# Chunk products laid out feature-outermost with tree sums, and the first phase's next layer norm moved into the pass before

## The chip, the cores and the metric

The kernel runs on one core of a Trainium2 chip. The metric is the device time of one execution in microseconds (us). The engines are named as in the profile: PE (TensorE), DVE (VectorE), ACT (ScalarE), POOL (GpSimd) and SP (SyncE, which here only issues DMAs).

## The reference

A model of two layers works on an input of 8 sequences of 512 tokens with 256 channels, in float32. Layer 0 is an RWKV-like mixer and a mixture of 16 experts. Layer 1 is a gated delta-rule recurrence, then attention and a mixture of 8 experts. The change touches two places, the mixer of layer 0 and the recurrence of layer 1:

```
# layer 0 mixer, after a layer norm of x (xx is x shifted by one token)
k = (x*mk + xx*(1-mk)) @ Wk.T ;  v, r likewise ;  kv = k * v
state_t = kv_t + decay * state_{t-1}
o_t     = r_t * (time_first * kv_t + state_t)
out     = layernorm(o) @ Wo.T          # then + x, layer norm, shared expert

# layer 1 recurrence, per batch entry and head (16 heads of 16 features)
q, k = rope(l2norm(silu(conv(x @ Wq)))), ...   # l2norm: x * rsqrt(sum(x*x) + 1e-6)
S  = S * exp(g_t)
S += k_t[:, None] * (b_t * (v_t - k_t @ S))[None, :]
o_t = q_t @ S
```

## The kernel before

The tokens are cut into 8 blocks (NBLK) of 64 time steps of all 8 sequences: 512 columns, four tiles of 128 rows. The order of the work is written by hand: each engine has its own instruction list, the lists meet at semaphores, and an engine does its list in order.

**First phase** (`first_layer`, run by `stages`). It is a software pipeline of 10 passes. Pass j does part a1 for block j, part a2 for block j-1 and part b for block j-2; passes 2 to 7 are a loop. Part a1 is: layer norm (`ln_stats` on DVE, `deviations` on ACT, which is a square root, `ln_rows` on DVE), turning to channel-major (`turn` on PE, L1033; `columns` on ACT, L1584), the three mixes on DVE (L2173, L2176), the projections (`mix_project`, PE L1041), the product k*v (DVE L2198), the state as 16 scans (L2202), the time_first term (L2211) and o (L2221, L2222), whose end is `o_ready`. Part a2 is: the mean over channels by a matmul (PE L1062, waits for `o_ready`), centring (DVE L2170), squares (ACT L1605), the variance by a matmul (PE L1074), and the output projection (PE L1104, added at L2154 on DVE). Part b is: the second layer norm (`statsb`, `normb`), its turn, routing logits (L1086) and a shared expert (`shared_hidden` PE L1052, `shared_silu` ACT L1589, `shared_gated` DVE L2150, then PE L1115, whose sum `z_added` ends the pass on DVE).

In the kernel before, DVE's list of a pass starts with `ln_stats(j)`, `ln_rows` of part b and `ln_rows(j)`. PE's list starts with the mean matmul of a2, then the turn of b, then the turn of a1.

**Recurrent phase** (`body`, run by `passes`). It has 11 passes. Pass j projects and convolves block j (`blk`), prepares block j-1 (`prep`, on DVE), runs the chain of 8 chunks of block j-2 (`chain`), and finishes the output of block j-3 (`outp`). There are 8 passes with `prep` (j = 1 to 8); five of them (j = 3 to 7) do all four parts. For the chain, DVE has one short instruction per chunk, G(c) = `kept` (L2097), placed between its other work; PE has `predict` and `update` (L1188 to L1217), ACT has `deltas` and `states` (L1671, L1680, L1684). `prep` is, in DVE's order: `sums` (L1997, sums of squares over the 16 features, of squares that ACT makes at L1724), `decays`, `normal` (L2020 on, after ACT's square root L1736), `gram_k`, `gram_q` for rows 0 to 3 and 4 to 7, `operands`, and two triangular solves (L2084, L2088). The squares need q and k, which SP loads into the tile RX after the solves of the pass before. `gram_k` and `gram_q` both call `products`: within chunks of 8 steps, every step times each earlier step, feature by feature, then a sum over the 16 features. x and y lie in memory as feature, then time: x[d, c, i] has a distance of 64 elements between features and of 1 between steps. `products` writes them as (chunk, pair, feature), so the innermost index of its multiplies runs over features; the sum is one `tensor_reduce` (L2050) over a contiguous innermost axis. Between `gram_q` and the solves stands `input_normal` (L2137 on), which waits for a square root on ACT (L1778); ACT issues that one behind `deltas` of chunk 6.

On PE, G(3) to G(6) alternate with output transposes (L1297), an output projection (L1255) and the convolutions (L1232, L1242).

Of the kernel before, what the change touches and what calls it, by code (L numbers as in the profile page):

```python
# [84 lines left out]
CH = 8  # L85
# [17 lines left out]
def two_layers(nc, a, out, scratch):  # L103
    ctx = ExitStack()
    with ctx:
# [463 lines left out]
        def stages(eng, body):  # L569


            body(0, True, False, False)
            body(1, True, True, False)
            with eng.Fori(2, NBLK) as j:
                body(j, True, True, True)
            body(NBLK, False, True, True)
            body(NBLK + 1, False, False, True)
# [434 lines left out]
        def _(pe):  # L1012
# [554 lines left out]
        def _(act):  # L1567
# [23 lines left out]
            def first_layer(j, a1, a2, b):  # L1591
# [3 lines left out]
                if a1:  # L1595
                    deviations(j, stats0_ready, mv, sd, std0_ready)
                if b:
                    columns(j2, turnedb, 6, lambda h: XFB[:, h, :].rearrange("p (b t) -> p b t", b=B), xTb_ready)
                if a1:
                    act.wait_ge(mixed.sem, mixed.at(j, 0))  # L1600
                    columns(j, turned0, 0, lambda h: XN[:, h, :, 1:TB + 1], xT0_ready)
# [17 lines left out]
                if a2:  # L1619
                    for h in range(KC):  # L1620
                        act.wait_ge(y_scaled.sem, y_scaled.at(j1, h + 1))
                        act.activation(KV2[:, h, :], T1[:, h, :], ACT.Identity, bias=vec0[:, 6, h:h + 1])\
                            .then_inc(y_ready.sem, 1)
                if b:
                    shared_silu(j2, 1)
                    apart(act)
                    act.activation(HN0[:, bass.ds(j2 * NT, NT), :], xnb, ACT.Copy).then_inc(hn_kept.sem, 1)
            stages(act, first_layer)
# [323 lines left out]
        def _(dve):  # L1952
# [80 lines left out]
            def products(x, y, j0, j1, shift, out):  # L2033
# [7 lines left out]
                x4, y4 = (z.rearrange("p d (c i) -> p c i d", i=CH) for z in (x, y))  # L2041
                pr = PR[:, 0:NCH * n * DH].rearrange("p (c n d) -> p c n d", c=NCH, d=DH)
                for j in range(j0, j1):
                    w = CH - j - shift
                    steps.mark(dve.tensor_tensor(  # L2045
                        pr[:, :, offs[j - j0]:offs[j - j0] + w, :], x4[:, :, j + shift:CH, :],
                        y4[:, :, j:j + 1, :].to_broadcast([P, NCH, w, DH]), ALU.mult))
# [111 lines left out]
            def first_layer(j, a1, a2, b):  # L2159
# [5 lines left out]
                if a1:  # L2165
                    ln_rows(j, std0_ready, sd, rs, mv, xn, norm0_ready)
# [27 lines left out]
                if a1:  # L2194
# [11 lines left out]
                    steps.after(steps.n)  # L2206
                if b:
                    shared_gated(j2, 1)
                if a1:
# [3 lines left out]
                    steps.after(steps.n)  # L2213
                if a2:
# [12 lines left out]
                steps.reset()  # L2227
            stages(dve, first_layer)
# [402 lines left out]
```

## Time and profile before

| what | value |
|---|---|
| median of 3 runs | 3317.76 us (3313.53 to 3327.99) |
| the profiled execution, own time | 3325.1 us |
| its span | 3323.4 us |
| busy PE / DVE / ACT over the span | 72% / 47% / 38% |
| mean granted clock of PE | 0.867 of full speed |

Times of the trace count from the start of the span. The first phase lies at about 55 to 440 us, the recurrent phase's preparation at about 860 to 1675 us. A line number such as L2045 is a line of the kernel before. "Idle before" is the time in which the engine had nothing running ahead of the instruction, and the arrow names what ended it.

### The profile page before, as it was taken

How to read it: one execution, taken by the hardware profiler on the slowest of the kernel's cores; microseconds unless marked ns; L12 is line 12 of the kernel's file. 1: busy time of each engine (PE TensorE's matmuls, PEld its weight loads, DVE VectorE, ACT ScalarE, POOL GpSimd, SP SyncE). 2: the span in 40 equal slices, each digit the busy share in tenths (PEclk: the TensorE clock that was granted, in tenths of full speed). 3: DMA queues.
4: the chain of work that ended last, by engine and by line, in shares of the span. 5: the costliest groups of instructions: out<-in, count | busy, mean ns of one | idle time of the engine just before them, and what ended most of it. 6: DMA issues, size and time to landing. Idle time of an engine off the chain costs nothing. (4 is left out here: it accounts for less than half of the span.)

```text
span 3323.4 us, 55942 instructions
## 1 busy us (share of the span) xinstructions
PE 2407.5 (72%) x19162; PEld 1290.9 (39%) x19163; DVE 1557.8 (47%) x3042; ACT 1260.0 (38%) x2397; POOL 326.4 (10%) x348
## 2 busy tenths in 40 slices
PE   3888822664767787778564868888887798999990
PEld 1445411442333444444233512222224454666650
DVE  2756530223477977778732246556563311111123
ACT  1222201221345676656562335455555211333320
POOL 0000034003111101110001210000000330000006
PEclk7888766998989998889787969999997799999995
DMA  8100012222555345553435442121110131111115
GB/s 233 59 0 0 0 43 90 85 85 64 185 114 123 84 93 110 135 124 80 81 67 188 143 132 62 51 61 51 51 52 0 51 126 57 48 44 44 46 42 149
DMA packets 301604, 270.35 MB, mean 81 GB/s; under 512 B 143584, under 2 KB 273776, under 8 KB 299376
## 3 DMA queue, kind: packets, MB, share of 16 engines
q1 hardware_dynamic: 288752, 233.25, 26.1%
q0 software_dynamic: 12672, 34.62, 3.6%
q8 instruction: 123, 2.02, 0.3%
q14 instruction: 57, 0.47, 0.0%
HBM read 145.44 MB, written 122.19 MB: 81 GB/s over the span
## 5 line engine op out<-in xcount | busy, mean ns | idle before, releaser
L2439 DVE TENSOR_REDUCE R<-PS 128x1 f32<-128x512 f32 x512 | 322.0, 684 | 157.2 <-PE PS L1369 150.5
L1857 ACT ACTIVATE R<-PS 128x512 f32<-128x512 f32 x512 | 276.4, 592 | 207.3 <-PE PS L1383 205.4
L1518 PE MATMUL PS<-EXP,R 128*128 x576 | 274.7, 600 | 0.0
L1369 PE MATMUL PS<-EXP 96*128 96x512 bf16 x512 | 188.8, 409 | 83.1 <-DVE R L2439 54.9
L2573 DVE TENSOR_TENSOR R<-R,PS 128x512 f32<-128x512 f32 x72 | 49.5, 687 | 372.0 <-PE PS L1518 372.0
L1680 ACT ACTIVATE EXP<-PS 32x512 f32<-32x512 f32 x256 | 150.7, 589 | 142.4 <-PE PS L1217 139.4
L1671 ACT ACTIVATE EXP<-PS 32x512 f32<-32x512 f32 x256 | 150.3, 587 | 103.9 <-PE PS L1196 89.5
L1383 PE MATMUL PS<-EXP 97*128 97x512 bf16 x512 | 159.0, 397 | 22.7 <-DMA EXP<-R 21.1
L1041 PE MATMUL PS<-EXP,WA 128*128 128x512 f32 x320 | 145.3, 603 | 3.9 <-DVE EXP L2176 3.9
L1392 PE MATMUL PS<-R,EXP 128*32 128x512 f32 x1024 | 141.6, 626 | 2.8 <-ACT R L1857 2.7
L1369 PEld LDWEIGHTS PS<-EXP 96*128 96x128 bf16 x512 | 45.5, 98 | 248.5 <-DVE R L2439 186.7
L2045 DVE TENSOR_TENSOR R<-R 128x896 f32<-128x896 f32 (+7 forms) x120 | 140.5, 1236 | 3.2 <-DVE EXP L2366 1.7
L1537 PE MATMUL PS<-EXP,R 128*128 x576 | 136.2, 379 | 0.8 <-ACT R L1926 0.8
L1518 PEld LDWEIGHTS PS<-EXP,R 128*128 128x128 f32 x576 | 99.8, 193 | 71.3 <-issue 71.1
L1537 PEld LDWEIGHTS PS<-EXP,R 128*128 128x128 f32 x576 | 109.4, 190 | 46.1 <-issue 35.0
L1160 PE MATMUL PS<-EXP,R 128*128 x320 | 92.3, 412 | 45.3 <-issue 44.2
L1188 PE MATMUL PS<-EXP 128*16 128x512 f32 x512 | 76.9, 670 | 64.6 <-DMA EXP<-u 64.6
L2288 DVE TENSOR_TENSOR R<-R,PS 128x128 f32<-128x128 f32 x80 | 23.0, 288 | 214.1 <-ACT R L1650 214.1
L1232 PE MATMUL PS<-R,EXP 32*32 32x512 f32 x1024 | 116.9, 596 | 5.9 <-ACT R L1706 5.9
L1488 PE MATMUL PS<-R,WA 128*128 x256 | 114.1, 605 | 7.6 <-DVEq L2552 7.6
L1217 PE MATMUL PS<-EXP 128*24 128x64 f32 x4096 | 83.5, 244 | 48.3 <-DMA EXP<-kp 32.3
L1205 PE MATMUL PS<-EXP,ident 128*128 128x512 f32 x128 | 84.3, 747 | 43.3 <-DVE EXP L2097 43.3
(331 smaller groups left out, 4172.3 us busy)
## 6 DMA issues: line engine op xcount, KB each, us to landing
EXP<-stack SPq DMA_DIRECT2D x384, 64.0 KB, 2.2
stack<-EXP SPq DMA_DIRECT2D x64, 192.0 KB, 2.7
xs<-WA SPq DMA_DIRECT2D x5, 2048.0 KB, 16.1
R<-xs SPq DMA_DIRECT2D x80, 128.0 KB, 2.1
ys<-R SPq DMA_DIRECT2D x80, 128.0 KB, 1.7
xs<-WA SPq DMA_DIRECT2D x4, 2304.0 KB, 17.4
WA<-xs SPq DMA_DIRECT2D x72, 128.0 KB, 2.0
ys<-WA SPq DMA_DIRECT2D x72, 128.0 KB, 1.7
```

The lines of the kernel that those rows point to most:

```text
L1041: last = nc.tensor.matmul(PS[:, bank + d, :], lhsT=w[:, h, d * P:d * P + P], rhs=x[:, h, :], start=h == 0, stop=h == KC - 1)
L1232: last = nc.tensor.matmul(PS[rows, bank, :], lhsT=CD[rows, m, h, tap, :], rhs=PRE[rows, m, h, :, tap:tap + TB], start=tap == 0, stop=tap = ...
L1369: nc.tensor.matmul(PS[:, s % 2, :], lhsT=q[0:SROWS, 0, hh, qt * P:qt * P + P], rhs=q[0:SROWS, 1, hh, :], start=True, stop=True).then_inc(m ...
L1383: nc.tensor.matmul(PS[:, 3 + hh, :], lhsT=q[0:SROWS + 1, 1, hh, kt * P:kt * P + P], rhs=q[0:SROWS + 1, 0, hh, :], start=True, stop=True).t ...
L1392: last = nc.tensor.matmul(PS[32 * hh:32 * hh + 32, 7, :], lhsT=VA[n // 4][:, kt, 4 * (n % 4) + hh, :], rhs=PT[kt % 2][:, hh, :], start=kt ...
L1518: last = nc.tensor.matmul(PS[:, bank, :], lhsT=XST[u][:, h, :], rhs=w[:, bass.ds(e, 1), h, :].rearrange("p e n -> p (e n)"), start=h == 0, ...
L1537: last = nc.tensor.matmul(PS[:, 7, 0:C], lhsT=HTT[1 - u][:, r, :], rhs=ed_w[:, bass.ds(e, 1), r, :].rearrange("p e n -> p (e n)"), start=r ...
L1671: last = act.activation(DBD[rows, :, 16 * a:16 * a + 16], PS[rows, 5, :].rearrange("p (m v) -> p m v", v=DH), ACT.Copy)
L1680: last = act.activation(SBD[rows, :, 16 * x:16 * x + 16], PS[rows, 6, :].rearrange("p (m v) -> p m v", v=DH), ACT.Copy)
L1857: act.activation(PT[kt % 2][:, hh, :], PS[:, 3 + hh, :], ACT.Exp, scale=DH ** -0.5)\
L2045: steps.mark(dve.tensor_tensor(pr[:, :, offs[j - j0]:offs[j - j0] + w, :], x4[:, :, j + shift:CH, :], y4[:, :, j:j + 1, :].to_broadcast([P ...
L2439: dve.tensor_reduce(MXS[n % 2][:, s:s + 1], PS[:, s % 2, :], AX.X, ALU.max)\
```

## The change

In the first phase, DVE computes the statistics of block j+1 (`ln_stats`) in pass j behind the scans, and its normalised rows (`ln_rows`) behind the time_first term, ahead of the sum of the output projection and of o. ACT takes the square root for block j+1 behind the affine of a2 and ahead of the second `shared_silu`. PE turns block j as the first thing of pass j, ahead of the mean matmul; its wait for `o_ready` of the pass before stays. The first block's norm is done ahead of the passes, and pass 7 leaves the loop as a copy without the next norm.

In the recurrent phase, `sums` is a tree of four additions in place, halving the features, and `products` writes (feature, chunk, pair), so its multiplies run over time steps in the innermost index, in runs of 8 down to 1 steps, and its sum is a tree of four additions over contiguous halves.

```
-            def first_layer(j, a1, a2, b):          # PE
+            def first_layer(j, a1, a2, b, nxt):
+                if a1:
+                    pe.wait_ge(o_ready.sem, o_ready.at(j, 0))
+                    turn(j, norm0_ready, xn, 0, turned0)
                 if a2:
                     pe.wait_ge(o_ready.sem, o_ready.at(j1, 1))
...
                     turn(j2, normb_ready, xnb, 6, turnedb)
-                if a1:
-                    pe.wait_ge(o_ready.sem, o_ready.at(j, 0))
-                    turn(j, norm0_ready, xn, 0, turned0)
...
                 if b:                                # ACT
                     deviations(j2, statsb_ready, mvb, sdb, stdb_ready)
                 if a1:
-                    deviations(j, stats0_ready, mv, sd, std0_ready)
+                    act.wait_ge(mixed.sem, mixed.at(j, 0))
+                    columns(j, turned0, 0, lambda h: XN[:, h, :, 1:TB + 1], xT0_ready)
...
+                if nxt:
+                    deviations(j + 1, stats0_ready, mv, sd, std0_ready)
                 if b:
                     shared_silu(j2, 1)
...
-                if a1:                               # DVE
-                    ln_stats(j, stats, mv, stats0_ready)
                 if b:
                     ln_rows(j2, stdb_ready, sdb, rsb, mvb, xnb, normb_ready)
-                if a1:
-                    ln_rows(j, std0_ready, sd, rs, mv, xn, norm0_ready)
...
+                if nxt:                              # behind the scans
+                    ln_stats(j + 1, stats, mv, stats0_ready)
                 if b:
                     shared_gated(j2, 1)
...
+                if nxt:                              # behind the time_first term
+                    ln_rows(j + 1, std0_ready, sd, rs, mv, xn, norm0_ready)
                 if a2:
                     dve.wait_ge(attn0_ready.sem, attn0_ready.at(j1, 1))
...
-                dve.tensor_reduce(RN, SQ.rearrange("p m d t -> p m t d"), AX.X, ALU.add).then_inc(ss_ready.sem, 1)
+                half = DH // 2                       # sums
+                while half > 1:
+                    steps.link(dve.tensor_tensor(SQ[:, :, 0:half, :], SQ[:, :, 0:half, :], SQ[:, :, half:2 * half, :],
+                                                 ALU.add))
+                    half //= 2
+                dve.tensor_tensor(RN, SQ[:, :, 0, :], SQ[:, :, 1, :], ALU.add).then_inc(ss_ready.sem, 1)
...
-                x4, y4 = (z.rearrange("p d (c i) -> p c i d", i=CH) for z in (x, y))   # products
-                pr = PR[:, 0:NCH * n * DH].rearrange("p (c n d) -> p c n d", c=NCH, d=DH)
+                x4, y4 = (z.rearrange("p d (c i) -> p d c i", i=CH) for z in (x, y))
+                m = NCH * n
+                pr = PR[:, 0:DH * m].rearrange("p (d c n) -> p d c n", d=DH, c=NCH)
...
+                half = DH // 2
+                while half > 1:
+                    steps.link(dve.tensor_tensor(PR[:, 0:half * m], PR[:, 0:half * m], PR[:, half * m:2 * half * m],
+                                                 ALU.add))
+                    half //= 2
+                steps.link(dve.tensor_tensor(out, PR[:, 0:m], PR[:, m:2 * m], ALU.add))
                 o = out.rearrange("p (c n) -> p c n", c=NCH)
-                steps.link(dve.tensor_reduce(o, pr, AX.X, ALU.add))
```

## Rows read from the trace of the kernel before

**Rows 1.** Busy time by stage: length, busy per engine, granted clock, DMA share, GB/s

```profile
55.00:440.00 385.00, 314.17 (x888) 178.74 (x888) 235.25 (x560) 93.78 (x150) 0.88 (x5) 0.81 0.12 40
860.00:1675.00 815.00, 598.72 (x11292) 330.23 (x11288) 641.69 (x991) 475.47 (x765) 56.11 (x59) 0.88 0.49 115
```

**Rows 2.** DVE in order of time, one pass boundary of the first phase

```profile
179.61 1.28 DVE L2198 TENSOR_TENSOR EXP<-EXP,PS 128x512 f32<-128x512 f32 x2 [8.98 <-PE PS L1041]
...
191.07 0.68 DVE L2222 TENSOR_TENSOR EXP<-EXP,PS 128x512 f32<-128x512 f32 x1
...
193.72 1.41 DVE L1971 BATCH_NORM_STATS2 stats<-X 128x6 f32 x4 [0.77 <-DVEq L76]
195.16 0.38 DVE L1974 BATCH_NORM_AGGREGATE mv<-stats 128x2 f32<-128x6 f32 x4
...
197.56 1.38 DVE L1988 TENSOR_SCALAR EXP<-X,mv,rs 128x256 f32 x4 [0.15 <-DVE rs L1981]
...
227.02 1.28 DVE L2198 TENSOR_TENSOR EXP<-EXP,PS 128x512 f32<-128x512 f32 x2 [8.98 <-PE PS L1041]
```

**Rows 3.** PE in order of time, the same boundary

```profile
186.29 3.62 PE L1115 MATMUL PS<-WA,R 128*128 128x256 f32 x16
191.81 3.57 PE L1062 MATMUL PS<-EXP,mean_mat 128*128 128x512 f32 x4 [1.90 <-DVE EXP L2222]
...
199.00 1.97 PE L1033 MATMUL PS<-ident,EXP 128*128 128x128 f32 x8 [0.46 <-DVE EXP L1988]
203.24 3.78 PE L1074 MATMUL PS<-EXP,mean_mat 128*128 128x512 f32 x4 [2.28 <-ACT EXP L1605]
```

**Rows 4.** ACT in order of time, the same boundary

```profile
176.17 0.60 ACT L1589 ACTIVATE R<-PS 128x512 f32<-128x512 f32 x1 [1.05 <-PE PS L1052]
...
177.73 1.28 ACT L1579 ACT_TABLE_LOAD   x1
190.62 0.30 ACT L1579 ACTIVATE R<-R,eps 128x4 f32<-128x4 f32 x1 [11.60 <-DVE R L1974]
...
201.07 1.08 ACT L1584 ACTIVATE EXP<-PS 128x512 f32<-128x512 f32 x2 [1.41 <-PE PS L1033]
202.04 1.15 ACT L1605 ACTIVATE EXP<-EXP 128x512 f32<-128x512 f32 x2
```

**Rows 5.** L1997 alone: count, duration ns min/median/max, first and last start us

```profile
L1997 DVE TENSOR_REDUCE EXP<-R x8: 3627/3679/3731, 886.6 to 1592.9; 128x128 f32<-128x2048 f32 x8
```

**Rows 6.** DVE in order of time, a recurrent pass with all four parts

```profile
1294.19 0.95 DVE L2020 RECIPROCAL EXP<-EXP 128x128 f32<-128x128 f32 x1 [1.46 <-ACT EXP L1736]
...
1306.70 7.70 DVE L2045 TENSOR_TENSOR R<-R 128x896 f32<-128x896 f32 x7 [0.25 <-DVE EXP L2366]
...
1345.39 0.17 DVE L2137 RECIPROCAL rs<-sd 128x4 f32<-128x4 f32 x1
```

**Rows 7.** Busy time in that pass, from its L1297 to chunk 6's predict

```profile
1304.45:1339.35 34.90, 34.13 (x569) 15.94 (x572) 33.99 (x45) 23.20 (x37) 0.00 (x0) 0.95 0.16 39
```

**Rows 8.** ACT in order of time, the same pass

```profile
1281.15 1.91 ACT L1724 ACTIVATE R<-R 128x2048 f32<-128x2048 f32 x1 [1.09 <-DMA R<-qkv]
...
1343.35 0.30 ACT L1778 ACTIVATE sd<-mv,eps 128x4 f32<-128x4 f32 x1
```

**Rows 9.** DVE groups by line and shape: count, busy us, mean ns, idle before

```profile
L2050 DVE TENSOR_REDUCE EXP<-R 128x224 f32<-128x3584 f32 x8 | 31.1, 3886 | 0.3
L2045 DVE TENSOR_TENSOR R<-R 128x896 f32<-128x896 f32 x16 | 30.5, 1903 | 3.2 <-DVE EXP L2366 1.7 <-PE PS L1297 1.5
...
L2071 DVE TENSOR_TENSOR R<-R 128x512 f32<-128x512 f32 x32 | 20.0, 686 | 0.3
...
L2114 DVE TENSOR_TENSOR R<-R 128x1024 f32<-128x1024 f32 x8 | 9.8, 1225 | 0.3
```

**Rows 10.** PE in order of time, the second and the last pass with prep

```profile
1011.64 2.07 PE L1205 MATMUL PS<-EXP,ident 128*128 128x512 f32 x2 [4.61 <-DVE EXP L2097]
...
1641.92 2.07 PE L1205 MATMUL PS<-EXP,ident 128*128 128x512 f32 x2 [5.88 <-DVE EXP L2097]
```

More of the change, by code:

```diff
@@ L569, in stages @@
         def stages(eng, body):
[L572 to L577, printed above, removed]
+            body(0, True, False, False, True)
+            body(1, True, True, False, True)
+            with eng.Fori(2, NBLK - 1) as j:
+                body(j, True, True, True, True)
+            body(NBLK - 1, True, True, True, False)
+            body(NBLK, False, True, True, False)
+            body(NBLK + 1, False, False, True, False)
         def passes(eng, body):
@@ L1589, in shared_silu, with first_layer @@
                 act.activation(Hh[:, n, :], PS[:, 7, :], ACT.Silu).then_inc(silu_ready.sem, 1)
-            def first_layer(j, a1, a2, b):
+            def first_layer(j, a1, a2, b, nxt):
                 j1, j2 = j - 1, j - 2
@@ L1595, in first_layer @@
                 if a1:
-                    deviations(j, stats0_ready, mv, sd, std0_ready)
+                    act.wait_ge(mixed.sem, mixed.at(j, 0))
+                    columns(j, turned0, 0, lambda h: XN[:, h, :, 1:TB + 1], xT0_ready)
                 if b:
                     columns(j2, turnedb, 6, lambda h: XFB[:, h, :].rearrange("p (b t) -> p b t", b=B), xTb_ready)
-                if a1:
-                    act.wait_ge(mixed.sem, mixed.at(j, 0))
-                    columns(j, turned0, 0, lambda h: XN[:, h, :, 1:TB + 1], xT0_ready)
                 if a2:
@@ L1627, in first_layer @@
                     act.activation(HN0[:, bass.ds(j2 * NT, NT), :], xnb, ACT.Copy).then_inc(hn_kept.sem, 1)
+            deviations(0, stats0_ready, mv, sd, std0_ready)
             stages(act, first_layer)
@@ L2045, in products @@
                     steps.mark(dve.tensor_tensor(
-                        pr[:, :, offs[j - j0]:offs[j - j0] + w, :], x4[:, :, j + shift:CH, :],
-                        y4[:, :, j:j + 1, :].to_broadcast([P, NCH, w, DH]), ALU.mult))
+                        pr[:, :, :, offs[j - j0]:offs[j - j0] + w], x4[:, :, :, j + shift:CH],
+                        y4[:, :, :, j:j + 1].to_broadcast([P, DH, NCH, w]), ALU.mult))
                 steps.after(steps.n)
+                half = DH // 2
[4 more added lines that the diff above has]
+                steps.link(dve.tensor_tensor(out, PR[:, 0:m], PR[:, m:2 * m], ALU.add))
                 o = out.rearrange("p (c n) -> p c n", c=NCH)
-                steps.link(dve.tensor_reduce(o, pr, AX.X, ALU.add))
                 return [(j, o[:, :, offs[j - j0]:offs[j - j0] + CH - j - shift]) for j in range(j0, j1)]
@@ L2157, in added, with first_layer @@
                                   PS[:, bank + 1, :].rearrange("p (i n) -> p i n", i=2), ALU.add).then_inc(done.sem, 1)
-            def first_layer(j, a1, a2, b):
+            def first_layer(j, a1, a2, b, nxt):
                 j1, j2 = j - 1, j - 2
-                if a1:
-                    ln_stats(j, stats, mv, stats0_ready)
                 if b:
                     ln_rows(j2, stdb_ready, sdb, rsb, mvb, xnb, normb_ready)
-                if a1:
-                    ln_rows(j, std0_ready, sd, rs, mv, xn, norm0_ready)
                 if a2:
@@ L2227, in first_layer @@
                 steps.reset()
+            ln_stats(0, stats, mv, stats0_ready)
+            ln_rows(0, std0_ready, sd, rs, mv, xn, norm0_ready)
             stages(dve, first_layer)
```

## The prediction

> **What bounds the kernel now.** I read the two stages that the change touches [rows 1]. The first phase has PE busy for 314 of 385 us at a granted clock of 0.81; DVE is busy for 235. In the stretch with the recurrent preparation DVE has 642 of 815 us and PE 599. Neither share says what a shorter instruction is worth, so I followed one pass of each in order of time.
>
> First phase. From one k*v to the next, 179.61 to 227.02, a pass takes 47.4 us. DVE waits 8.98 us for the second projection (L1041) and then works through to o, which ends at 191.75, 12.1 us behind the start of k*v [rows 2]. The mean matmul waits for that o, and PE stands still for 1.90 us before it; there are further gaps up to the variance matmul at 203.24 [rows 3], which ACT's squares release [rows 4]. From that matmul on to the next second projection PE runs without a gap. So a pass is as long as PE's fixed stretch plus the time from k*v (179.61) to the variance matmul (203.24), 23.6 us. That second time is what the change moves.
>
> While PE does the mean matmul (3.57 us), DVE does the statistics of the next block and both sets of rows. That is the point to keep: these rows are not free, but today they lie beside a matmul.
>
> Recurrent phase. The eight passes with prep start 101 us apart on average (886.6 to 1592.9 is seven of them) [rows 5]. In a full pass DVE waits for ACT's square root at L2020 (1.46 us), begins the products of gram_k at 1306.70 and reaches input_normal at 1345.39 without a wait above 0.3 us [rows 6]. This looks like a DVE-bound stretch. But PE, from the transposes L1297 to the predict of chunk 6, is busy for 34.13 of 34.90 us [rows 7]: two engines are full at once. input_normal needs a square root (L1778) that ACT gives at 1343.65 and issues behind deltas of chunk 6 [rows 8], so behind that full PE. DVE came 1.7 us after it.
>
> **The first phase, worked out.** Count from k*v as zero. Removed from the head of a pass: statistics and rows of block j. Added to the tail, ahead of o:
>
> - Statistics 1.41 + 0.38, with their handover 1.85 us [rows 2].
> - A new wait. ACT now has the next square root ahead of the second silu, and that root waits for the statistics. Silu and square root need a table load each, 1.28 us [rows 4]. So behind the statistics come root 0.30, load 1.28, silu 0.60: 2.2 us, 2.3 with handovers, in which DVE waits for its gate product. Before, that silu was done at 176.77, ahead of the scans, and its gate product ran without a wait. Behind DVE the second matmul of the shared expert (L1115) waits too.
> - Rows 1.38 with reciprocal and handover: 1.7 us.
>
> o therefore ends at 12.1 + 5.9 = 18.0. Before, from o (191.75) to the variance matmul (203.24) it took 11.5 us. Now PE does: the turn of the next block, which still waits for o, 1.3 (between the 1.97 of its slow row and what a faster clock gives); then the mean matmul 3.6, beside which DVE only has the rows of part b; the turn of b 1.2, beside the centring; columns 1.08 and squares 1.15 on ACT [rows 3, 4]. That is 8.4 us. The head gets 3.1 us shorter, the tail 5.9 longer: +2.8 us for each boundary.
>
> The first two boundaries (passes 0 to 1 and 1 to 2) have no silu to wait for, but a shorter head to win from as well; I take them alike. Seven boundaries (the next norm is in passes 0 to 6) give +20 us. Bounds: the shift is 1 us if the mean matmul gets the fast clock (L1115 does 16 × 256 columns in 3.62 us where the mean matmul's 4 × 512 take 3.57 [rows 3], so 1.8 is the other level) and 5 if the half clock reaches further: +7 to +35. The unrolled pass 7 costs some code, which I put at nothing; its cover is PE's full stretch.
>
> By the Trainium skill, ScalarE: Activation LUTs, "What ACT_TABLE_LOAD costs", a switch is 1283 ns and about 1380 ns of drain, 2.66 us in all. The load of 1.28 in [rows 4] agrees with the first half; with the second, five passes with a silu would lose another 6.9 us, and the sum would be 3314.
>
> **The recurrent phase, worked out.** A contiguous addition or product costs 686 ns for 512 elements and 1225 for 1024: 1.05 ns an element and 0.15 us each [rows 9]. The present multiplies, with 64 elements between neighbours, take 1903 ns for 896, or 7.70 us for gram_k's 3584 elements, 2.15 ns an element [rows 6, 9]. A pass has 3584 + 3328 + 1280 = 8192 products in 15 instructions: 17.6 us now, 8.6 + 2.2 = 10.8 after. The three sums cost 3.886 us per 3584, 8.9 us now; as trees they are 12 additions of 15/16 of the elements, 8.1 + 1.8, with nine more handovers of 0.04: 10.2. Net 5.5 us of DVE a pass, 2.7 of it in gram_k. Runs shorter than eight stand in no row: I take the contiguous price because L2071 writes runs of eight at it; the upper bound is the present 2.15, which leaves a loss of 1.3.
>
> `sums` falls from 3.68 us [rows 5] to 1920 × 1.05 + 4 × 0.15 = 2.6 us. I cost that at nothing: L2020 waits for a root on ACT that stands behind the chain of chunk 1 and deltas of chunk 2, and its wait of 1.46 becomes 2.5. Without the cover it would be worth 1 us a pass.
>
> What 5.5 us are worth, pass by pass:
>
> - Five full passes. PE can move by what it lacks of full, 0.8 us, so the root for input_normal comes at about 1342.9 instead of 1343.65, and DVE, which would be there at 1339.9, waits 3 us. It was at 1345.39: gain 2.5 us on DVE. The stores and loads behind operands start up to 5.5 us earlier, and the next pass begins with waits for loads (1.09 us before L1724). Between 2.5 and 4.5, taken as 3.2: 16 us.
> - The first pass with prep has no chain: all 5.5 and a little of sums, 6 us.
> - The second has no outp: PE waits 4.61 us for G(4) [rows 10], so gram_k's 2.7 come through; then PE is full. 3 us.
> - The last has no convolutions: PE waits 5.88 us for G(5) [rows 10] and more behind it. All 5.5.
>
> Sum 16 + 6 + 3 + 5.5 = 30.5, say 31; bounds 20 and 50.
>
> **Sum.** -31 + 20 = -11 us. On the profiled execution's own 3325.1 that is 3314; it lay 7.3 us above the median of the runs, so against 3317.8 I say 3307.
>
> **Rivals.**
>
> A. As worked out: 3307, with an own range of 3296 to 3318. Chance 0.52. It lies at the edge of what a measurement of this kernel can tell, about 0.5% or 16.6 us.
>
> B. The first phase loses nothing: the norm in the tail is made good by the shorter head, because ACT's root and silu find slack or the clock rises. For it: four PE gaps at the head. Against it: the turn still waits for o. Then -31: 3287. Chance 0.16.
>
> C. DVE's whole saving passes into the time, because the earlier stores take DMA waits away or PE's full stretch starts earlier. 8 × 5.5 = 44 less, 20 more: 3294. Against it: 34.13 of 34.90. Chance 0.10.
>
> D. Slower: short runs are no cheaper than strided ones. The multiplies run over rows of 7 down to 1 elements, and each row may cost a fixed start. From 2.0 ns an element, all told, on, the net of multiplies and trees is zero; at 2.15 it is +1.3 × 8 = 10, with +20 in the first phase: 3348. For it: no row shows short runs. Chance 0.08. By the Trainium skill, SBUF — State Buffer, "Door 1: The DMA port swizzle", accesses within one line of 16 bytes run at full bandwidth and crossing to a new line costs. By that nearly all runs are cheap and only lone elements pay; [rows 9] agree for distances of 256 bytes, and for shorter runs no run shows it.
>
> E. The first phase loses more: PE stands still ahead of L1115 for 3.4 us and again ahead of the turn, and the matmuls behind run at half clock, as L1062 does against L1115 [rows 3]. 3.6 us in each of five passes is +18: 3325. Chance 0.14.
>
> **How the numbers follow.** Predicted: A's 3307. Faster by over 0.5% (under 3301): B, C and a quarter of A, 0.39. Slower by over 0.5% (over 3334): D and a little of E, 0.09. The rest, 0.52, is within. For 8 in 10 the range reaches into B and C below and over E above: 3280 to 3330.
>
> **What would show it.** Right: o in a loop pass of the first phase ends about 18 us behind k*v; DVE waits some 2.3 us for ACT L1589's successor at the gate product; a pass takes about 50 us. In the recurrent phase the multiplies of gram_k take 4.4 to 4.8 us, the largest tree about 4.2, L2137's successor waits about 3 us for the root, and passes with prep start about 97 us apart. Wrong: multiplies near 7 us (D), 95 us apart (C), a first-phase pass of 47 us (B) or 54 (E).

## The result and the profile after

The changed kernel takes 3289.33 us (median of 5 runs, 3283.64 to 3298.66) against 3324.52 for the kernel before in the same session: ratio 0.9913, 95% interval 0.9893 to 0.9933. Timed a second time beside other experiments it came to 3285.72, ratio 0.9888 (0.9866 to 0.9909). So it is about 1% faster; predicted were 3307 and a range of 3280 to 3330. The range held the time, but not the sum: one of its two terms came with the wrong sign, and a loss behind the recurrence, which the sum did not have, hid a third of that error.

Four marks in VectorE's program cut the profiled executions into stages: the first MAX8 behind the first phase, the first and the last `sums`, and the reciprocal of MSQ that ends the recurrence.

| stretch, us | before | after | difference | predicted |
|---|---|---|---|---|
| up to the end of the first phase | 437.1 | 422.7 | -14.4 | +20 |
| from there to the first sums | 449.6 | 448.6 | -1.0 | 0 |
| seven passes, first to last sums | 706.3 | 677.6 | -28.7 | -25 |
| last sums to the end of the recurrence | 181.3 | 177.5 | -3.8 | -5.5 |
| behind the recurrence, code unchanged | 1549.2 | 1561.2 | +12.0 | 0 |

**The first phase.** VectorE in order of time at one pass boundary of the changed kernel, which answers to [rows 2]:

```profile
182.10 1.28 DVE L2207 TENSOR_TENSOR EXP<-EXP,PS 128x512 f32<-128x512 f32 x2 [8.98 <-PE PS L1042]
...
187.66 1.40 DVE L1973 BATCH_NORM_STATS2 stats<-X 128x6 f32 x4 [0.25 <-DVE EXP L2211]
189.10 0.38 DVE L1976 BATCH_NORM_AGGREGATE mv<-stats 128x2 f32<-128x6 f32 x4
191.75 0.69 DVE L2163 TENSOR_TENSOR R<-R,PS 128x512 f32<-128x512 f32 x1 [2.27 <-ACT R L1590]
...
194.21 1.38 DVE L1990 TENSOR_SCALAR EXP<-X,mv,rs 128x256 f32 x4 [0.15 <-DVE rs L1983]
...
199.24 0.68 DVE L2235 TENSOR_TENSOR EXP<-EXP,PS 128x512 f32<-128x512 f32 x1
...
225.18 1.29 DVE L2207 TENSOR_TENSOR EXP<-EXP,PS 128x512 f32<-128x512 f32 x2 [8.55 <-PE PS L1042]
```

The order is the one forecast: statistics, a wait of 2.27 us for the silu at the gate product (2.3 forecast), rows, and o ends at 199.92, 17.8 us behind k*v (18.0 forecast). Yet the pass takes 43.1 us and not 50. TensorE at the same boundary, which answers to [rows 3]:

```profile
192.49 5.41 PE L1116 MATMUL PS<-WA,R 128*128 128x256 f32 x16 [3.54 <-DVE R L2163]
200.06 1.70 PE L1034 MATMUL PS<-ident,EXP 128*128 128x128 f32 x8 [2.16 <-DVE EXP L2235]
201.55 3.00 PE L1066 MATMUL PS<-EXP,mean_mat 128*128 128x512 f32 x4
204.39 1.04 PE L1034 MATMUL PS<-ident,R 128*128 128x128 f32 x8
207.63 1.98 PE L1075 MATMUL PS<-EXP,mean_mat 128*128 128x512 f32 x4 [2.21 <-ACT EXP L1604]
209.46 1.85 PE L1087 MATMUL PS<-WA,R 128*128 128x16 f32 x16
211.16 3.68 PE L1053 MATMUL PS<-R,WA 128*128 128x512 f32 x8
```

The variance matmul (L1075) begins 25.5 us behind k*v, 1.9 later than the 23.6 before. But its four matmuls take 1.98 us where they took 3.78. Behind it stood, in the kernel before:

```profile
206.82 3.44 PE L1086 MATMUL PS<-WA,R 128*128 128x16 f32 x16
210.09 6.59 PE L1052 MATMUL PS<-R,WA 128*128 128x512 f32 x8
```

So the logits take 1.85 us against 3.44, and the first eight of the shared expert 3.68 against 6.59. The stretch from the variance to the next k*v, PE's "fixed stretch", fell from 23.8 to 17.6 us. First before, then after (length, busy time of PE, PEld, DVE, ACT, POOL, granted clock, DMA share, GB/s):

```profile
203.24:227.02 23.78, 23.78 (x53) 12.23 (x54) 9.88 (x13) 7.92 (x11) 0.00 (x0) 0.73 0.00 0
207.63:225.18 17.55, 17.55 (x53) 8.93 (x54) 8.93 (x12) 6.37 (x9) 0.00 (x0) 1.00 0.00 0
```

The same 53 records, at a granted clock of 1.00 (2.4 GHz throughout) instead of 0.73 (in part at 1.2 GHz). The whole stage shows it too and answers to [rows 1]; the second line is the stage of the seven passes:

```profile
55.00:422.60 367.60, 290.03 (x888) 168.06 (x888) 233.03 (x523) 106.80 (x160) 0.00 (x0) 0.89 0.12 42
871.30:1548.90 677.60, 540.57 (x9999) 293.38 (x9997) 513.75 (x960) 425.83 (x683) 51.36 (x54) 0.90 0.54 121
```

In the first phase there are 888 matmul records before and after, with 24 us less busy time and a clock of 0.89 instead of 0.81. The boundary shown is not alone. From the third k*v to the eighth, five full passes, the time from k*v to the variance grew by 1.5 us a pass on average (23.7 to 25.2) and the fixed stretch fell by 4.3 (22.8 to 18.5), 14 us in all. The two boundaries ahead of these cost 5 us, and the end of the phase, where no next norm is, is 5.5 us shorter, also with less busy time of TensorE (50.6 instead of 55.8 us). That adds up to the 14.4.

ScalarE, which answers to [rows 4], shows what the 2.27 us are made of:

```profile
189.51 0.30 ACT L1580 ACTIVATE sd<-mv,eps 128x4 f32<-128x4 f32 x1 [10.60 <-DVE mv L1976]
189.83 1.28 ACT L1590 ACT_TABLE_LOAD   x1
191.12 0.60 ACT L1590 ACTIVATE R<-PS 128x512 f32<-128x512 f32 x1
```

Root, load and silu stand behind one another with 0.02 us between them. The prediction weighed a drain of 1.38 us from the Trainium skill (ScalarE: Activation LUTs, "What ACT_TABLE_LOAD costs"); these rows show the 1.28 of the load and no such time beside it.

**The recurrence.** VectorE in a full pass, which answers to [rows 6], and two of its groups by shape, which answer to [rows 9] (count, busy us, mean ns, idle before):

```profile
1261.60 0.95 DVE L2027 RECIPROCAL EXP<-EXP 128x128 f32<-128x128 f32 x1 [1.45 <-ACT EXP L1738]
...
1275.23 4.50 DVE L2053 TENSOR_TENSOR R<-R 128x896 f32<-128x896 f32 x7 [0.25 <-DVE EXP L2381]
1279.76 3.81 DVE L2059 TENSOR_TENSOR R<-R 128x1792 f32<-128x1792 f32 x3
1283.61 0.39 DVE L2062 TENSOR_TENSOR EXP<-R 128x224 f32<-128x224 f32 x1
...
1310.82 0.18 DVE L2150 RECIPROCAL rs<-sd 128x4 f32<-128x4 f32 x1 [3.00 <-ACT sd L1780]
```

```profile
L2053 DVE TENSOR_TENSOR R<-R 128x896 f32<-128x896 f32 x16 | 17.4, 1084 | 3.2 <-DVE EXP L2381 1.7 <-PE PS L1298 1.5
...
L2053 DVE TENSOR_TENSOR R<-R 128x128 f32<-128x128 f32 x16 | 6.2, 388 | 0.0
```

gram_k's multiplies fell from 7.70 to 4.50 us (4.4 to 4.8 forecast), its tree takes 4.2 (4.2), input_normal waits 3.00 us for its root (3.0), and passes with prep start 96.8 us apart (97). Runs of seven cost 1084 ns for 896 elements, 1903 before; lone elements stay dear, 388 ns for 128 against 426. The Trainium skill (SBUF — State Buffer, "Door 1: The DMA port swizzle") has accesses within one line of 16 bytes at full bandwidth and a penalty for each that crosses to a new line. The lone elements agree with it. Runs of seven, which cross lines too, show no such penalty: by the prediction's price for contiguous elements 896 come to 1.09 us, an estimate.

### The profile page after: what moved, and what is told of

Its sections match the earlier page's. It is cut to its first block and busy times, and to the rows that moved or that the text cites. A ratio compares the mean times of both kernels' runs of the same rounds, so it can differ in the third digit from the quotient of the medians.

```text
span 3287.6 us, 56013 instructions
## 1 busy us (share of the span) xinstructions
PE 2396.9 (73%) x19162; PEld 1285.0 (39%) x19163; DVE 1500.3 (46%) x3138; ACT 1272.9 (39%) x2407; POOL 326.1 (10%) x348
## 5 line engine op out<-in xcount | busy, mean ns | idle before, releaser
L2454 DVE TENSOR_REDUCE R<-PS 128x1 f32<-128x512 f32 x512 | 322.8, 685 | 166.8 <-PE PS L1370 157.1
L1218 PE MATMUL PS<-EXP 128*24 128x64 f32 x4096 | 84.3, 245 | 45.1 <-ACT EXP L1673 25.5
L1007 POOL DMA_INDIRECT R<-ys,WA x64 | 60.8, 950 | 558.3 <-DMA ys<-WA 539.1
L1218 PEld LDWEIGHTS PS<-EXP 128*24 128x24 f32 x4096 | 72.3, 118 | 107.1 <-issue 45.8
```

Source lines behind the costliest of these rows:

```text
L1218: last = nc.tensor.matmul(PS[32 * x:32 * x + DH + CH, 6, 64 * m:64 * m + 64], lhsT=ZK[:, g, b2, 4 * x + q, c4, :], rhs=DBD[:, 4 * m + x, : ...
L2454: dve.tensor_reduce(MXS[n % 2][:, s:s + 1], PS[:, s % 2, :], AX.X, ALU.max)\
```

## The experiments

The theory after the result (T): the products give what their own busy time gives, and the move of the norm makes the path over the other engines longer but brings TensorE at its full clock into the second half of a pass. Against it: the norm is simply hidden and the clock has no part (R1), the first phase's gain came by chance with one execution (R2), the products are the whole gain (R3). Theory F, on the position of code, came with the first runs and is told below.

"Unread" matmuls are work in addition whose output nobody reads. Times are medians, ratios are against the kernel before in the same session (its own time is that of the first). The stretches are those of one profiled execution each, which can lie some us off the median. "Stops" is the time for which VectorE stood in the attention loop's maxima with nothing in the trace that it waited for.

| kernel | us | ratio (95%) | first phase ends | seven passes | behind the recurrence | stops |
|---|---|---|---|---|---|---|
| before | 3320.0 | 1 | 437.1 | 706.3 | 1549.2 | 5.2 |
| after | 3289.3 | 0.9913 (0.9893 to 0.9933) | 422.7 | 677.6 | 1561.2 | 8.2 |
| after again | 3285.7 | 0.9888 (0.9866 to 0.9909) | 420.7 | 677.3 | 1561.6 | 8.3 |
| products only | 3272.1 | 0.9854 (0.9831 to 0.9878) | 434.1 | 668.8 | 1543.2 | 0 |
| norm only | 3317.6 | 0.9991 (0.9978 to 1.0004) | 422.6 | 707.6 | 1554.1 | 5.1 |
| before, gaps filled | 3299.1 | 0.9929 (0.9912 to 0.9947) | 410.9 | 711.3 | 1551.2 | 5.3 |
| after, silu first | 3269.4 | 0.9844 (0.9826 to 0.9862) | 409.3 | 685.1 | 1554.5 | 8.5 |
| ... and turn free | 3269.4 | 0.9853 (0.9831 to 0.9875) | 411.3 | 677.1 | 1552.4 | 8.5 |
| after, root early | 3284.7 | 0.9891 (0.9872 to 0.9910) | 419.8 | 665.5 | 1564.3 | 8.6 |
| after, old sums | 3285.4 | 0.9899 (0.9880 to 0.9917) | 421.1 | 680.3 | 1557.7 | 5.1 |
| after, 32 instructions ahead of the loop | 3269.8 | 0.9842 (0.9824 to 0.9860) | 419.6 | 677.5 | 1547.1 | 0 |
| all of it | 3242.3 | 0.9758 (0.9735 to 0.9781) | 399.4 | 667.7 | 1547.5 | 0 |
| all of it, old norm | 3243.7 | 0.9747 (0.9734 to 0.9760) | 409.5 | 679.1 | 1539.2 | 0 |

**Products alone.** The kernel before with the new `sums` and chunk products.

```diff
- dve.tensor_reduce(RN, SQ.rearrange("p m d t -> p m t d"), AX.X, ALU.add).then_inc(ss_ready.sem, 1)
+ while half > 1: ...                      # the tree of the change
...
- pr = PR[:, 0:NCH * n * DH].rearrange("p (c n d) -> p c n d", c=NCH, d=DH)
+ pr = PR[:, 0:DH * m].rearrange("p (d c n) -> p d c n", d=DH, c=NCH)
...                                        # the multiplies and the tree as in the change
```

> The kernel before with the new chunk products and the new sums alone; the first phase is as before. Theory T (the products give what their own busy time gives, and the norm gives the rest): about -32 us against the kernel before, since the recurrent part of the changed kernel came out 32.5 us shorter, so a ratio near 0.990; the first phase's end stays within 4 us of 437. Rival R3 (the products are the whole gain): the same time as the changed kernel, and a first phase that does not differ from it, 423. Rival R2 (the first phase's gain came by chance with that execution): this first phase too may come out anywhere from 423 to 437.

3272.1 us, 48 less than before, where T had 32, and less than the changed kernel, which has the same products. The first phase is as before (434.1), the recurrence 45 us shorter. The gain of the products is real and larger than forecast; that the whole change gives less asks for a loss elsewhere.

**The norm alone.** The changed kernel with the old products and sums: the same lines the other way.

> The changed kernel with the old chunk products and the old sums: the norm's move alone. T (the move makes the path over the other engines longer, but TensorE comes at its full clock into the second half of each pass): the first phase ends at 421 to 426 instead of 437, the mean granted clock of 55 to 423 us is 0.87 to 0.90 instead of 0.81, the gate product still waits 2.3 us for its silu; the whole is 8 to 16 us shorter than before, ratio 0.995 to 0.998. Rival R1 (the norm is simply hidden, the clock has no part in it): the same time, but with matmul durations behind the variance as before (3.8 us for its four, 6.6 for the first eight of the second projection). Rival R3: no gain. Rival of the prediction (the move costs 2.8 us a boundary): 20 us slower, ratio 1.006.

The first phase is 14.5 us shorter, at a clock of 0.89 as in the changed kernel, and its variance matmuls take 1.98 us at the same boundary. So the gain of the stage comes neither by chance with one execution nor from the products. But the time fell by 2.5 us only, where T had 8 to 16, and the interval includes 1: 5 us of the 14.5 went behind the recurrence in the profiled execution. By the total, R3 stands: the move of the norm as made is worth nothing that can be measured.

**Filling TensorE's gaps in the kernel before.** The norm stays where it was; unread matmuls stand in the gaps of [rows 3].

```diff
+ def filler(bank, n):
+     for _ in range(2 * n):
+         nc.tensor.matmul(PS[:, bank, 0:C], lhsT=ident[:, :], rhs=wT[:, 0, 0, :], start=True, stop=True)
...
  last.then_inc(mu_ready.sem, 1)              # behind the mean matmuls
+     filler(2, 4)
...
  turn(j, norm0_ready, xn, 0, turned0)        # ahead of the variance
+     filler(2, 4)
...
  last.then_inc(z_ready.sem, 1)               # behind z
+     filler(0, 4)
```

> The kernel before with the old order of the norm, and twenty-four more matmuls of 128x256 whose output nobody reads in each of the five full passes of the first phase: eight behind z, eight behind the mean matmuls, eight behind the turn of the next norm, where TensorE idles 1.9 to 2.3 us. Old products. T (what the move of the norm gave is TensorE's clock in the second half of a pass): if the added work holds the clock up, the variance takes 2.0 instead of 3.8 us and the first eight matmuls of the second projection 3.7 instead of 5.0 to 6.6, and the first phase becomes up to 6 us x 5 = 30 us shorter less what the added work itself keeps waiting (2 to 6 us a pass): between -25 us and 0. Rival R1 (the clock has no part): no faster matmuls behind the variance, and 0 to +30 us.

TensorE in order of time in this kernel (a first version, with twelve matmuls of 128x512 that read another weight, gave no time):

```profile
184.76 3.62 PE L1058 MATMUL PS<-WA,ident 128*128 128x256 f32 x16
188.21 1.88 PE L1066 MATMUL PS<-EXP,mean_mat 128*128 128x512 f32 x4
189.93 3.62 PE L1058 MATMUL PS<-WA,ident 128*128 128x256 f32 x16
193.38 1.04 PE L1033 MATMUL PS<-ident,R 128*128 128x128 f32 x8
194.26 1.04 PE L1033 MATMUL PS<-ident,EXP 128*128 128x128 f32 x8
195.13 3.62 PE L1058 MATMUL PS<-WA,ident 128*128 128x256 f32 x16
198.59 1.88 PE L1082 MATMUL PS<-EXP,mean_mat 128*128 128x512 f32 x4
...
202.01 3.68 PE L1052 MATMUL PS<-R,WA 128*128 128x512 f32 x8
```

```profile
55.00:410.80 355.80, 329.11 (x1176) 211.11 (x1176) 231.61 (x523) 93.12 (x150) 0.00 (x0) 0.95 0.13 43
```

TensorE does 288 matmul records more and is done 26 us earlier. The path over the other engines is no shorter: the variance begins 24.0 us behind k*v (174.62), 23.6 before. Every matmul between z and the second projection is simply at full speed, and k*v comes each 41.4 us instead of 46.0 to 47.4. This is the decisive run for the clock, since it moves no norm, and R1 falls with it. It also bears on what the move costs by itself: the fixed stretch is 17.4 us here and 17.6 in the changed kernel's pass, both at a clock of 1.00, so the 1.7 us between 41.4 and 43.1 lie in the path from k*v to the variance, 24.0 against 25.5. That is the direction of the prediction's 2.8; a part of it is TensorE's clock in that path (1.00 here, 0.87 there), which no run separates. What the move won, it won with the clock.

**The silu ahead of the next root.** In the changed kernel, ScalarE does its second silu first.

```diff
+ if b:
+     shared_silu(j2, 1)
  if nxt:
      deviations(j + 1, stats0_ready, mv, sd, std0_ready)
  if b:
-     shared_silu(j2, 1)
```

> The changed kernel with ScalarE's second silu of the shared part ahead of the next norm's root: the gate product no longer waits for root, table load and silu. By the waits alone: the 2.3 us wait of the gate product goes in the five full passes; the root then comes behind the silu and two table loads go between them as before, so that the rows of the next norm may wait up to 1 us: -6 to -11 us against the changed kernel, ratio to before 0.988 to 0.990. By the clock (T): the wait's end only counts if TensorE stays at its full clock from the variance on; if the shorter idle brings it another gap ahead of the variance the stretch behind it becomes up to 6 us longer and the kernel is as the changed one or slower.

The wait at the gate product is gone and the pass takes 40.7 us; the first phase ends 11 to 13 us earlier (two executions of the changed kernel), and the wait explains 2.3 x 5 = 11. The time falls by 16 to 20 us against the two timings of the changed kernel, more than the 6 to 11 expected; the profiled execution, the slowest of its five (3276.4), shows the 11 to 13 alone.

**The turn not behind o.** To that, the wait for o ahead of TensorE's turn is taken out; the turn has a wait of its own for the rows.

```diff
  if a1:
-     pe.wait_ge(o_ready.sem, o_ready.at(j, 0))
      turn(j, norm0_ready, xn, 0, turned0)
```

> The kernel with the silu ahead of the root, and TensorE's turn of the next norm no longer behind o: it goes into the 3.8 us in which TensorE idles ahead of it, as soon as the rows are normed. By the waits: the turn's 1.8 us leaves the path from o to the mean matmuls, -1.5 us a pass in five full passes, -8 us against the kernel with the silu first, ratio to before 0.981 to 0.983. By the clock: the turn splits the idle, which can only help. Rival: DVE's deviations and ScalarE's squares, not the turn, set the variance; then the gain is that of the turn all the same, since the mean matmuls come ahead of both; a gain of nothing would say that the added rows of x (the wait ahead of the mean matmuls) end last.

No gain, the same 3269.4 and a ratio whose interval overlaps; 8 us were expected. TensorE shows why, here at one boundary:

```profile
191.05 1.04 PE L1034 MATMUL PS<-ident,EXP 128*128 128x128 f32 x8
194.98 3.00 PE L1065 MATMUL PS<-EXP,mean_mat 128*128 128x512 f32 x4 [2.90 <-DVE EXP L2235]
198.81 1.94 PE L1034 MATMUL PS<-ident,R 128*128 128x128 f32 x8 [0.82 <-DVE R L1990]
202.95 3.51 PE L1074 MATMUL PS<-EXP,mean_mat 128*128 128x512 f32 x4 [2.21 <-ACT EXP L1603]
```

The turn did leave the path, but now two short idles precede the variance, which is back at 3.51 us, where it was 1.98 at this boundary with the silu first alone. In the three passes behind it the variance takes 1.98 to 1.99 us again, but the mean matmuls 3.78, where they took 2.4 to 3.4 with the silu first. So the variance begins 23.2 to 23.5 us behind k*v in four of the five passes, against 22.8 to 23.1, and these three passes take 41 us against 40.4 to 42.4. I expected that splitting the idle "can only help"; that was wrong. What the turn's move took off the path, slower matmuls put back.

**The root ahead of the sixth deltas.** In the changed kernel, ScalarE takes the root for the input norm one step earlier.

```diff
  S(5)
- D(6)
  if outp:
      act.activation(sd[:, :], mv[:, :, 1], ACT.Sqrt, bias=eps[:, 0:1]).then_inc(xstd_ready.sem, 1)
+ D(6)
```

> The changed kernel with ScalarE's root of the input norm ahead of its sixth group of deltas, so that the norm's reciprocal on VectorE does not wait for it. By the waits (T): the 3.0 us wait goes in five full passes and the two around them; ScalarE's deltas come 0.3 us and a table load (1.3 us) later, and what reads them (the last chunk's decays) may wait that long: -8 to -15 us against the changed kernel of this call. Rival: the table loads it adds go into the path of the deltas, and nothing is gained, 0 to +10 us.

Inconclusive as a time: 3284.7 against 3285.7 in the same session. The waits of VectorE over the seven passes (us in total, times, longest), first of the changed kernel, then of this one:

```profile
DVE EXP L2110 <- ACT R L1686: 70.8, 12, 12.1
...
DVE rs L2150 <- ACT sd L1780: 15.7, 5, 3.8
```

```profile
DVE EXP L2110 <- ACT R L1686: 79.8, 12, 15.1
```

The 15.7 us for the root are gone, 9 us more are now waited for ScalarE's evictions, and the seven passes are 12 us shorter in this execution. It was the fastest of its six (3276.2); the part behind the recurrence was still the longest of all, 1564.3. The 8 to 15 us that were expected stand in the stage and not in the median.

**The old sums.** In the changed kernel, one reduce again instead of the tree of `sums`.

```diff
- while half > 1: ...
+ dve.tensor_reduce(RN, SQ.rearrange("p m d t -> p m t d"), AX.X, ALU.add).then_inc(ss_ready.sem, 1)
```

> The changed kernel with the sums of squares as one reduce again (3.6 instead of 2.7 us on VectorE, in all eight passes). By the prediction the sums' saving is worth nothing, since VectorE waits for the root of the norms behind it anyway: the same time as the changed kernel, ratio to before 0.988 to 0.992, first phase and gate wait as there. Rival: the saving is on the path; then 0.9 us x 8 = 7 us slower, ratio 0.991 to 0.994.

3285.4 us against 3289.3 and 3285.7 of the changed kernel: costing that edit at nothing was right. The place of the wait was not: L2027 waits 1.45 us for its root with the shorter sums as well, where the prediction had 2.5; the time won is waited one instruction earlier, 1.23 us ahead of L2118 where the old sums leave 0.45.

**The changed kernel again, and 32 instructions ahead of the attention loop.** The two stretches that the changed kernel lost against the products alone run the same code in both.

> The changed kernel once more, beside the others of this call. The products alone came out 48 us shorter than before (ratio 0.9854), the norm alone 2.5 us (0.9991), the two together 31 us (0.9913), and by their profiles the two together lose 9 us in the seven recurrent passes between the first and the last sums (677.6 against 668.8 us) and 18 us behind the recurrence (1561 against 1543 us), where all run the same code. If these losses belong to this kernel, they are there again: ratio 0.990 to 0.993, recurrent stretch about 678, rest about 1561. If they are what one execution differs from another in untouched stages, the ratio goes towards 0.985 to 0.988 and the stretches come out elsewhere between 669 and 685, 1543 and 1561.

They are there again, 677.3 and 1561.6: they belong to the kernel. In the part behind the recurrence VectorE shows where it starts. At the end of the attention loop's first pass, the changed kernel:

```profile
2056.15 0.69 DVE L2485 TENSOR_TENSOR X<-X,PS 128x512 f32 x1 [1.04 <-PE PS L1449]
2059.37 0.69 DVE L2454 TENSOR_REDUCE R<-PS 128x1 f32<-128x512 f32 x1 [2.53 <-issue]
2061.65 2.68 DVE L2454 TENSOR_REDUCE R<-PS 128x1 f32<-128x512 f32 x4 [1.59 <-issue]
```

L2485 is the last line of the loop's body and L2454 the first: this is the jump back. VectorE stands 2.53 us at it and 1.59 one reduce later, and nearly the same at 2209.00. In the kernel before there is one stop of 2.6 at each of the two jumps, with the products alone none. The DMA rows for just these two stops, 2056.84 to 2059.37 and 2059.37 to 2061.65, have one packet of an instruction queue each (packets, MB, share) and no other transfer:

```profile
q14 instruction: 1, 0.01, 1.1%
q14 instruction: 1, 0.01, 1.4%
```

Over the whole execution that queue has 57 packets before, 58 after, 47 with the products alone. So VectorE's stops go with fetches of instructions. The Trainium skill names such a case (Runtime: NRT & Kernel Launch, "Instruction fetch mechanics"): a taken branch whose target is not among the instructions at hand has to fetch them first. The trace agrees. The same section of the Trainium skill calls the crossing to the next block mostly hidden; if the second stop is such a crossing, its 1.59 us were not. Where the body lies depends on how many instructions stand ahead of it, and the change alters that number (one more unrolled pass, the trees).

```diff
+ for _ in range(64):
+     dve.wait_ge(const_ready, 1)   # two to an instruction; long fulfilled
  maxima(0, 0)
```

> The changed kernel with 64 waits on a semaphore that is long there, which stand as 32 instructions in VectorE's program ahead of the attention loop, where VectorE idles 20 us; nothing else. Theory F (what the changed kernel loses behind the recurrence against the kernel with the products alone, 1561 against 1543 us, comes from where its code lies: at both backward jumps of the attention loop VectorE stands 2.5 and 1.6 us with nothing in the trace that it waits for, 8.2 us in all, in the products-alone kernel 0, and TensorE's clock falls behind it): the stops are gone or fall elsewhere, the granted clock of the loop's second and third pass rises from 0.91 towards 0.98, and the part behind the recurrence takes 1543 to 1552 us; the whole 8 to 18 us less than the changed kernel, ratio to before 0.983 to 0.987. Rival (the part behind the recurrence is longer for another reason): the stops go and nothing is won, ratio as before, 0.988 to 0.992.

```profile
2052.98 0.69 DVE L2485 TENSOR_TENSOR X<-X,PS 128x512 f32 x1 [1.04 <-PE PS L1449]
2053.69 5.09 DVE L2454 TENSOR_REDUCE R<-PS 128x1 f32<-128x512 f32 x8
```

The stops are gone (48 packets), the part behind the recurrence is 14 us shorter, and the kernel 16 us faster than in the changed kernel's second timing, with intervals that do not touch, for instructions that compute nothing. Only 8.2 us are the stops. The loop's second and third pass, the two behind the jumps, first in the changed kernel, then here:

```profile
2056.20:2205.80 149.60, 121.32 (x602) 39.80 (x600) 89.93 (x173) 79.78 (x164) 0.00 (x0) 0.93 0.21 57
2205.80:2355.80 150.00, 122.64 (x602) 39.29 (x600) 89.87 (x172) 79.78 (x164) 0.00 (x0) 0.93 0.20 57
```

```profile
2053.00:2196.30 143.30, 118.70 (x602) 38.77 (x600) 89.62 (x172) 79.84 (x164) 0.00 (x0) 0.96 0.22 59
2196.30:2339.50 143.20, 118.88 (x602) 38.85 (x600) 89.67 (x173) 79.84 (x164) 0.00 (x0) 0.96 0.23 59
```

These two passes make 13 of the 14 us. The same 602 matmul records are busy 6.4 us less at a clock of 0.96 instead of 0.93, and TensorE idles 6.7 us less. Theory F had the clock rise from 0.91 towards 0.98; the size was less, the direction right.

**All of it, and all of it without the move of the norm.** The first is the changed kernel with the silu first, the turn free, the early root, the 32 instructions and fourteen unread matmuls a pass. The second is the products-only kernel with the early root and the gaps filled as above.

```diff
+ filler(2, 6)                                 # first kernel, ahead of the variance
  pe.wait_ge(squared.sem, squared.at(j1, 2))
...
  last.then_inc(z_ready.sem, 1)
+ filler(0, 8)                                 # behind z
```

> The changed kernel with all of it: the silu ahead of the next norm's root, the turn of the next norm not behind o, eight unread matmuls of 128x256 behind z and six ahead of the variance in each full pass of the first phase, the input norm's root ahead of the sixth deltas, and the 32 waits ahead of the attention loop. By the runs so far (T and F): against the changed kernel's marks the first phase ends at 398 to 408 instead of 421 to 423, since the variance is back at 2.0 us (3.5 with the turn freed alone, where TensorE idled twice and its clock fell); the seven recurrent passes take 662 to 670 us instead of 677; the part behind the recurrence 1545 to 1555 instead of 1561: 3240 to 3262 us in all, ratio 0.976 to 0.982. If the gains do not add up, 0.984 as the best so far.

> The kernel before with the new products and sums, the twenty-four unread matmuls a pass that hold TensorE's clock, and the input norm's root ahead of the sixth deltas: all that was won, without the move of the norm. T and F: the first phase ends near 411 as in the kernel before with the unread matmuls (410.9), against 399.4 in the kernel with all of it; the seven recurrent passes take 662 to 670 us, the part behind the recurrence 1543 to 1549: 3245 to 3258 us, ratio 0.977 to 0.982, so that the move of the norm, with the silu and the turn put right, is worth 8 to 12 us of the 78. Rival (the move of the norm is worth nothing once the clock is held): the same as the kernel with all of it, 0.976, first phase 399 to 403.

3242.3 and 3243.7 us: both are about 2.5% faster than the kernel before and beat the changed one. In the first the variance takes 1.88 us again and a pass 40.2. Between the two the first phase differs by 10 us as forecast, but the time does not (ratios 0.9758 and 0.9747). In the profiled executions it does: that of the second kernel is the longest of its five, 3252.2 us, 10 more than the first's. Of its other stages the seven passes are 11 us longer, where 662 to 670 was expected and 679.1 came, the end of the recurrence 3 and the rest behind it 8 shorter, in code that is the same in both. So by the medians the rival holds that the move is worth nothing once the clock is held; by its own stage it is worth 10 us, and no run shows where the medians lose them.

## Why the prediction was right or wrong

- **The order and the waits of the first phase: right.** Gate product 2.27 us (2.3), o at 17.8 (18.0), variance 1.9 us later (2.8).
- **PE's fixed stretch: wrong, and this is the step that failed.** The prediction wrote that "a pass is as long as PE's fixed stretch plus the time from k*v (179.61) to the variance matmul" and moved only the second. The first is not fixed: at the boundary shown it is 23.8 us at the clock that it had before and 17.6 at the one that it got. That it could move was to be seen: [rows 3] have the variance at 3.78 us, and the text itself used 1.8 as the other level of the same shape, but only for the mean matmul. Which way the clock would go, those rows do not tell. Over the five full passes -4.3 against +1.5 a pass makes -14; the first two boundaries came as forecast (+5, forecast +5.6), and the end of the phase gave another -5.5, also with the clock: +20 became -14. Rival B, "the clock rises", had this mechanism in half a sentence, 0.16; its 3287 us lies near the time by luck, since it had the first phase at nothing lost and nothing behind the recurrence. The filled gaps show that the clock alone does it. Rival E did see the slower z (5.41 us) but expected half clock in what follows; at this boundary the mean matmuls still took 3.00 us and the variance 1.98.
- **The recurrent sum: right within what the same code differs by.** Five full passes -18.4 (-16), the first -5.3 (-6), the second -5.0 (-3), the last -3.8 (-5.5), in all -32.5 (-31). The 3 us wait for the root stood where it was forecast, and the sums were worth nothing. With the same recurrent code the products-only kernel takes 12 us less (9 in the seven passes, 3 behind them), so the closeness of -31 is partly luck.
- **The unchanged rest: missing.** No term had the 12 us behind the recurrence. The code ahead of the attention loop changed in length, and its jumps back stopped VectorE for 8.2 us instead of 5.2; the two passes behind the jumps take 6.5 us more. Another 4 us lie in the attention's last pass, a copy behind the loop without a stop: 139.3 us at a clock of 0.95 before, 143.4 at 0.93 after, and still 142.8 at 0.93 with the 32 instructions. So the stops do not explain these, and their cause stays open. Costing "some code" of the unrolled pass at nothing, with PE's stretch for its cover, looked only at the place where the code runs.
- **The total.** Of the 25 us between the -11 forecast and the -36 of the two profiled executions, the first phase makes -34, the recurrence with the stretch ahead of it -2.5, the rest +12. The likeliest case, no change beyond 0.5%, did not come; the range held because it reached into B, and because the loss that no term had took back a third of the first phase's error. That is luck.

What stays open: why the seven passes differ between kernels whose code there is the same (668.8 us with the products alone, 677 to 678 in the changed kernel, 685.1 with the silu first), so that gains in one stage come back in the total or do not. TensorE is busy there for 537 to 543 us, and the mean granted clock is 0.89 to 0.90 in all of them, lower in the shortest (0.890) than in the changed kernel (0.896), so the clock does not put these values in order. Neither do the length of the first phase or the stops.

## What to carry to other kernels

Before calling a stretch of matmuls fixed, look at which of the two clock levels its rows stand, and price it at both; an edit that moves idle time ahead of it can change its length more than the waits do, and matmuls that nobody reads can be the cheapest cure. An edit that changes how many instructions an engine has can also move every loop behind it: compare the stops without a releaser at the jumps back, and the instruction queue's packets, before crediting a stage's gain or loss to the edit. Cut the profiles into stages at fixed marks, since a gain of 10 us in one stage need not show in the total, and hold the profiled execution against the median: it can be the fastest or the slowest of its kind.

## What the runs showed of the hardware that was not expected

- 288 more matmul records in the first phase made it 26 us shorter (granted clock 0.95 instead of 0.81).
- Taking one wait away from TensorE won nothing: at one boundary the variance took 3.51 us instead of 1.98, at the three behind it the mean matmuls 3.78 instead of 2.4 to 3.4.
- A loop whose body is the same stops VectorE for 0, 5.1 to 5.3, or 8.2 to 8.6 us in two jumps back, depending on the instructions ahead of it, and a packet of the instruction queue lies in the stops. The loop's second and third pass take 140 to 143 us in the four kernels without stops, 145 to 151 with one stop at each jump, 150 to 153 with two; behind the recurrence the four took 1539 to 1547.5 us, the nine executions with stops 1549 to 1564.
